# One-hot lane rows of the slot placement on ScalarE instead of VectorE, in a graph and expert network on one core

## The edit

For each of the 98 tiles, ScalarE makes `lane_hot` in two activations: the square of column number minus lane, into a ring of two, and then the rectified value of one minus that square, which is one where they are the same and zero elsewhere. VectorE makes the negated lanes once, and in the loop the two halves of `tile_hot` alone. TensorE waits for both engines.

```diff
+        lane_down, apart = sb("lane_down", [P, 2, NTP]), sb("lane_apart", [P, 2, P])
...
+        lanes_known, squared, lane_made = sem("lanes_known"), sem("lane_squared"), sem("lane_hot_made")
...
                 nc.scalar.activation(m[1], m[1], ACT.Exp).then_inc(exped, 1)
+
+                def square(t):
+                    i, k = t // 2, t % 2
+                    if t >= 2:
+                        act.wait_ge(lane_made, t - 1)
+                    nc.scalar.activation(apart[:, t % 2, :], counts[:, :], ACT.Square, bias=lane_down[:, k, i:i + 1]).then_inc(squared, 1)
+                act.wait_ge(lanes_known, 1)
+                square(0)
+                for t in range(2 * NT):
+                    if t + 1 < 2 * NT:
+                        square(t + 1)
+                    act.wait_ge(squared, t + 1)
+                    if t >= HOT_RING:
+                        act.wait_ge(placed, t - (HOT_RING - 1))
+                    nc.scalar.activation(lane_hot[:, t % HOT_RING, :], apart[:, t % 2, :], ACT.Relu, bias=g.ones[:, 0:1], scale=-1.0).then_inc(lane_made, 1)
...
                 for t in range(2 * NT):
                     pe.wait_ge(hot_made, t + 1)
+                    pe.wait_ge(lane_made, t + 1)
                     nc.tensor.matmul(ps_p[:, 0:2 * SLOT_TILES], lane_hot[:, t % HOT_RING, :],
...
                 link(nc.vector.tensor_copy(lane_of[:, :, :], slot_i[:, :, :]))
+                nc.vector.tensor_scalar(lane_down[:, :, :], lane_of[:, :, :], -1.0, None, ALU.mult).then_inc(lanes_known, 1)
...
                     if t >= HOT_RING:
                         dve.wait_ge(placed, t - (HOT_RING - 1))
-                    nc.vector.tensor_scalar(lane_hot[:, t % HOT_RING, :], counts[:, :], lane_of[:, k, i:i + 1], None, ALU.is_equal)
                     for v, value in enumerate((g.lane[:, 0:1], float(i + NTP * k + 1))):
```

## The program it belongs to

```python
def _L0_ffn_ref(x, Wg, bg, bias, W1, b1, W2, b2):
    x_flat = x.reshape(-1, D_MODEL)
    gate_logits = x_flat @ Wg + bg + bias
    topk_vals, topk_idx = jax.lax.top_k(gate_logits, TOP_K)
    topk_w = jax.nn.softmax(topk_vals, axis=-1)
    combine = (jax.nn.one_hot(topk_idx, NUM_EXPERTS, dtype=x.dtype) * topk_w[..., None]).sum(axis=1)
    h = jax.nn.relu(jnp.einsum('td,edh->teh', x_flat, W1) + b1)
    y = jnp.einsum('teh,ehd->ted', h, W2) + b2
    out = jnp.einsum('ted,te->td', y, combine)
    return out.reshape(x.shape)
```

## Where the time went without the edit

| | |
|---|---|
| time, median of 3 runs | 8900.64 us (8880.43 to 8921.43) |
| the profiled execution's own time | 8882.92 us |
| its span in the profile | 8881.1 us |
| busy: PE | 5428.2 us (61%) |
| busy: DVE (VectorE) | 4454.9 us (50%) |
| busy: POOL | 3504.0 us (39%) |
| busy: ACT (ScalarE) | 1746.0 us (20%) |
| placing loop, first to last start of its matmuls | 3811.4 to 3863.7 us of the span |

### Profiler output for the unedited kernel

The page is one execution under the profiler, slowest core; times in us unless marked ns, Lnnn a source line. Parts: engine busy times, 40 slices in busy tenths (PEclk is TensorE's granted clock), DMA queues, the critical chain, the costliest instruction groups (busy, mean ns, idle before and its releaser), DMA issues. The chain is left out here.

```text
span 8881.1 us, 99764 instructions
## 1 busy us (share of the span) xinstructions
PE 5428.2 (61%) x21514; PEld 3790.7 (43%) x21515; DVE 4454.9 (50%) x9208; ACT 1746.0 (20%) x4671; POOL 3504.0 (39%) x3714
## 2 busy tenths in 40 slices
PE   1155555556555555479845555555555555599999
PEld 1144444444444444346533333333343444466666
DVE  8955555555555555752444444444444444543333
ACT  4122122122212221312310000000111111143333
POOL 0035555445545555424244444445554545410000
PEclk8577777777777777789966666666676666699999
DMA  1021111111111111221443333233333333310000
GB/s 36 2 67 39 39 38 40 38 37 41 38 37 38 38 39 38 65 97 64 128 116 85 90 88 85 85 90 97 101 100 94 99 96 98 105 21 7 7 7 29
DMA packets 386686, 545.92 MB, mean 61 GB/s; under 512 B 121215, under 2 KB 242326, under 8 KB 386454
## 3 DMA queue, kind: packets, MB, share of 16 engines
q0 software_dynamic: 143488, 307.98, 13.6%
q1 hardware_dynamic: 243094, 236.74, 8.8%
HBM read 487.46 MB, written 56.97 MB: 61 GB/s over the span
## 5 line engine op out<-in xcount | busy, mean ns | idle before, releaser
L552 POOL DMA_INDIRECT got<-table,st_idx x3328 | 3169.2, 952 | 3111.0 <-DVE weighted L690 1223.8
L624 PE MATMUL ps_sum<-weighted,hot 128*128 128x260 f32 x6656 | 2333.4, 511 | 2344.6 <-DVE acc L698 1578.6
L624 PEld LDWEIGHTS ps_sum<-weighted,hot 128*128 128x128 f32 x6656 | 1616.6, 256 | 2935.5 <-DVE acc L698 1642.6
L698 DVE TENSOR_TENSOR acc<-acc,ps_sum 128x260 f32 x1664 | 706.9, 425 | 3108.9 <-DMA y_rows<-y_e,slot_home 1270.8
L690 DVE TENSOR_TENSOR weighted<-got,ps_weight 128x2048 f32<-128x2048 f32 x416 | 948.9, 2281 | 10.3 <-issue 6.7
L583 ACT ACTIVATE ps_weight<-z 128x32 f32<-128x32 f32 x416 | 83.6, 201 | 4114.9 <-DVE z L678 2956.1
L611 PE MATMUL ps_score<-score_split,hot_t 128*128 x3328 | 241.2, 188 | 468.6 <-issue 251.2
L2998 DVE SCALAR_TENSOR_TENSOR x_res<-ps_yf,comb,x_res 128x256 f32 x392 | 189.7, 484 | 640.9 <-PE ps_yf L2906 640.9
L649 DVE TENSOR_TENSOR hot<-ps_score,row_loc 128x1024 f32<-128x1024 f32 x416 | 506.6, 1218 | 7.1 <-PE ps_sum L624 0.2
L611 PEld LDWEIGHTS ps_score<-score_split,hot_t 128*128 128x128 bf16 x3328 | 197.5, 104 | 697.4 <-issue 679.0
L2886 PE MATMUL ps_hf<-acc,ws_f 128*128 (+2 forms) x896 | 347.8, 541 | 6.6 <-ACTq L2933 6.6
(11 more groups left out here) (523 smaller groups left out, 7135.5 us busy)
## 6 DMA issues: line engine op xcount, KB each, us to landing
spread<-row_list SPq DMA_DIRECT2D x416, 256.0 KB
got<-table,st_idx POOLq DMA_INDIRECT x3328
gate_xin<-ball_rows SPq DMA_DIRECT2D x99, 128.0 KB
got_y_e<-y_rows SPq DMA_DIRECT2D x10, 896.0 KB
table<-row_e SPq DMA_DIRECT2D x50, 130.0 KB
ball_rows<-xt SPq DMA_DIRECT2D x10, 640.0 KB
mix_xin<-ball_rows SPq DMA_DIRECT2D x50, 128.0 KB
xn_rows<-xs_m SPq DMA_DIRECT2D x49, 128.0 KB, 1.7
```

The lines of the kernel that those rows point to most:

```text
L552: pool.indirect_dma_start(got[:, r, k, :], None, table, bass.IndirectOffsetOnAxis(ap=st_idx[:, r, k:k + 1], axis=0))\
L624: last = nc.tensor.matmul(ps_g[:, p % 2, 0:AW], hot[:, r % 2, k, :], weighted[:, r % 2, k, :], start=(k == 2 * p), stop=(k == 2 * p + 1))
L698: nc.vector.tensor_tensor(acc[:, ds(b * AW, AW)], acc[:, ds(b * AW, AW)], ps_g[:, p % 2, 0:AW], ALU.add).then_inc(added, 1)
```

## A guess before measuring

The prediction took VectorE to pace the placing loop before and ScalarE after: 0.66 against 0.54 us a step, 98 x 0.12 = +12 us, plus about 0.5 us for the first square. It named 8911 us, range 8888 to 8932 us.

## Measured

About level: a run takes 0.31% more time than it did.

The changed kernel took 8927.15 us (median; 8859.8 to 8962.59), the kernel before 8896.77 us in the runs beside it. The ratio is 1.0031, with a 95% interval of 1.0018 to 1.0043: slower by 16 to 38 us.

A forecast was written before the change was run, and what follows sets the result against it.

The forecast's parts named there:

- 16 us saved if ScalarE kept up: Placing loop: VectorE without lane_hot needs about 0.38 us a step, saving 98 x 0.16 = 16 us if ScalarE keeps pace.
- The step on ScalarE, forecast at 0.66 us: Placing loop: ScalarE's two activations a step take 0.37 + 0.03 + 0.26 = 0.66 us, against 0.54 before.
- The start interval behind an activation with one pointer: ScalarE in the placing loop: the rectifier can start about 0.26 us after the square ahead of it.
- The duration of the rectifier: ScalarE in the placing loop: a 128-column activation with one bias pointer takes about 0.37 us, counted in full each step.
- the signal: ScalarE in the placing loop: 0.03 us a step between the rectifier's end and the square waiting for it.
- The 0.12 us a step: Placing loop: the predicted loss per step, 0.66 us on ScalarE against 0.54 us before.
- the 12 us: Placing loop: the predicted total loss, 98 x 0.12 = +12 us.
- The wait for the rectifier just ahead: ScalarE in the placing loop: square t+1 waits for rectifier t-1, so the full 0.37 us counts each step.
- a rival in which pointers cost nothing: ScalarE's activations: a step of about 0.46 us and a kernel 8 us faster; no chance of its own was given.
- the loop's loss to reach the end in full: After the placing loop: the expert stage begins only after the last placement, so the loop's gain or loss shows in the end time.
- the first square: Ahead of the placing loop: ScalarE's first square adds about 0.5 us.

## Review

### Why the prediction was right, and which terms were too small

**The pace of the loop.** The main cause of the measured outcome is that ScalarE needs 0.722 us for its two activations of a step, where VectorE made all three rows of a step in 0.539 us. Over the 97 steps of the placing loop that is 70.0 us against 52.3 us, 17.7 us more. After the change the matmuls waited 39.3 us for ScalarE's rows in 96 of 98 steps. The prediction said that ScalarE would become the slowest engine of the loop, and it did: with four places for the squares and no bias pointer in the rectifier's place, and nothing touched on the other engines, a step fell to 0.488 us and the loop to 47.3 us.

**What VectorE gains.** The prediction put VectorE at 0.38 us a step once relieved, 16 us saved if ScalarE kept up. In the first steps after the change, before the ring was full, VectorE did take 0.38 us a step. With ScalarE making the lane rows of every second tile only, a step took 0.457 us, which is the mean of VectorE's 0.54 and 0.38 us; the loop was then 7.9 us shorter than before the change. The gain exists, and the change gives it away because VectorE waits 23.7 us for places in the ring.

**The step on ScalarE, forecast at 0.66 us.** The mechanism was right, and two of its terms were too small. The start interval behind an activation with one pointer was taken as 0.26 us; it was 0.29 us between two such activations in a row, and 0.31 us from a square that had waited to the rectifier behind it. The duration of the rectifier was taken as 0.37 us and was 0.385 us. With 0.033 us for the signal this makes 0.308 + 0.385 + 0.033 = 0.726 us, which is what 95 of the 97 steps took (0.725 to 0.727 us); the average is 0.722, since the last rectifier has no square ahead of it. The 0.12 us a step that the prediction added became 0.18 us, and the 12 us became 17.7 us. Both terms had been pieced together from activations that read PSUM or a single column; the trace before has no activation of 128 columns with one pointer, so nothing in it gave either of them directly.

The Trainium skill has both numbers, in "ScalarE: Activation LUTs", section "What ACT_TABLE_LOAD costs": an activation whose bias is a pointer takes about 280 ns plus 0.833 ns a column, and each pointer adds about 93 ns. For 128 columns an estimate by that page is 387 ns; the traces agree where activations overlap, with 385 to 387 ns and a difference of 92 ns without the pointer. The page says too that activations in a row overlap by about 93 ns, which would be a start interval of 0.29 us; the traces agree, with 0.29 us where nothing was waited for.

**The wait for the rectifier just ahead.** The prediction said that the ring of two makes the next square wait for the rectifier right before it, so that a full duration and not a start interval stands in the step. This is shown: with a ring of four and nothing else changed, a step fell from 0.722 to 0.580 us, and the loop from 70.0 to 56.3 us. That leaves 4.0 us to the loop before the change, which is the price of two activations with a pointer each, fully pipelined.

**The pointer.** The prediction named a rival in which pointers cost nothing, 0.46 us a step and a kernel 8 us faster. The pointer does cost: an exponential without a bias in the rectifier's place took 293 ns in place of 385, and a step 0.630 us. With the ring of four as well a step took 0.488 us, under the 0.539 us before the change. The function changed with the pointer, and no run separates the two; that it is the pointer is argued from the one-column activations, 203 ns without and 295 ns with one. Neither pointer was taken off the square.

**From the loop to the whole time.** The prediction took the loop's loss to reach the end in full. The traces show it for the stages right behind the loop: from the last placing matmul to the last copy of `row_e`, past the experts, it took 610.7 us before and 611.0 us after the change, and 609.7 to 613.2 us in the five variants, whose loops took from 44 to 294 us (tile view of `row_e`, before and after the change).

```profile
L2158 ACT COPY row_e<-ps_r_e x50: 428/432/442, 4362.4 to 4474.4; 128x328 f32<-128x328 f32 x50
```

```profile
L2176 ACT COPY row_e<-ps_r_e x50: 427/432/435, 4405.1 to 4518.7; 128x328 f32<-128x328 f32 x50
```

The whole time agrees: with eight more squares a step the loop grew by 241.7 us (247 us with what comes ahead of it) and the time by 256 us (214 to 311). Ahead of the loop the first square and the negated lanes cost 0.4 us, where the prediction had 0.5.

The loop and its start thus make 18 us, near the lower end of the measured 16 to 38 us; the ratio's middle is 28 us. Whether the other 10 us are anything is open. A fixed cost of about 10 us for the larger program or its layout, which four variants of the changed kernel would all have, is neither shown nor excluded: their ratios less the difference of their loops leave about +17, -6, +7 and +4 us, each with some 20 us either way, and all four are measured against the same runs of before. The profiled executions differ by 54.9 us, and most of that is of no use: 25.7 us had come before the routing stage began, and 12.1 us in the second aggregation (from the first load of `gate_xin` to the last matmul that reads it: 4492.1 to 7661.3 us before, 4536.5 to 7717.8 us after), where the program is the same. How far such stretches scatter is seen in the four variants that ran on one chip: by the same program their profiled executions came to the end of the router's scores (the last `rows<-ps_r_m`), ahead of the routing stage, between 3734.9 and 3784.2 us.

**Sum and range.** The prediction's own terms give 8900.64 + 12 + 0.5 = 8913 us; it named 8911 without a reason for the 2 us. Against its +12 us the loop lost 17.7 us, and the total by its middle 28 us, more than twice as much. That 8927.15 us lies in the range, 5 us from its upper end, says little for the terms and is in part luck: the range is 44 us wide, about as wide as the scatter of the three runs before (8880 to 8921 us).

### What to carry to other kernels

An engine that is idle is not a free engine: before a part of a loop moves to it, its step has to be summed by start intervals and durations, and compared with the step that sets the pace now, and with small tiles the fixed part of each instruction decides that (here, by an estimate from two rows of the trace before: the same activation took 671 ns with 384 columns and 777 ns with 512, so 128 columns make some 106 of the rectifier's 385 ns). Where two instructions on the same engine feed each other through a ring of two, one of them waits for the full duration of the other in each step; two more places took 14 us of 70 off the loop here. And an effect of 18 us in 8900 is read from the loop's own rows, where one step is like the next to a few nanoseconds (0.725 to 0.727 us in 95 of the 97 steps after the change), not from the total, which varied by 97 us from run to run in the kernel before.

### What the runs showed of the hardware that was not expected

**How a start follows on the end ahead.** An activation that waited for nothing nearly always started 92 to 96 ns before the end of the one ahead of it, whether that one lasted 293 or 386 ns. One that had to wait for the one right ahead started 32 to 35 ns after its end. So the wait cost some 126 ns a step, and it lengthened the square too: the 96 squares that had waited took 401 to 402 ns, and with the ring of four 96 of the 97 that had not took 386 to 388 ns, the same instruction on the same data. Together this is the 0.14 us a step that the ring of four gave back. Where ScalarE made the lane rows of every second tile only, 44 of the 49 rectifiers started after the end ahead too, and all 44 took 401 to 402 ns. Why a start on an engine that has run out takes 15 ns more is open.

**A matmul that looks shorter and isn't.** The record of the placing matmul took 338 ns after the change and 337 to 339 ns in the four variants in which ScalarE made all lane rows, against 362 ns before and 360 ns where the two engines shared them. But it also starts later behind its weight load: 30 to 31 ns after it, against 4 to 5 ns. From the start of the weight load to the end of the matmul it is 366 ns before and 369 ns after the change (medians; these ends are modelled), so nothing got faster. It also explains why the matmul's idle time grew by 20.0 us and the loop by only 17.7: 24 ns in each of 98 steps went from one to the other. It isn't the distance between matmuls, since the later start was also seen at 0.488 us a step and the earlier one at 0.457; why it starts later is open. The granted clock was 0.50, the lower of TensorE's two levels (1.2 GHz), in the loop of both traces, as the windows view shows (busy us and count of PE, PEld, DVE, ACT and POOL, then granted clock, DMA share and GB/s), first of before, then of after:

```profile
3811.40:3864.10 52.70, 35.38 (x98) 10.18 (x98) 52.24 (x292) 0.00 (x0) 0.00 (x0) 0.50 0.27 93
```

```profile
3837.70:3908.10 70.40, 33.09 (x98) 10.15 (x98) 44.56 (x193) 66.72 (x193) 0.00 (x0) 0.50 0.19 66
```
